# Order check first, and the tables, the row preparation and the node stage in one block without loops

### What does this kernel compute?

```python
h = relu(layernorm(x))
msg_src, msg_dst = h @ w_src + b_src, h @ w_dst
message = msg_src[edge_src] + msg_dst[edge_dst]
message = message * edge_weight * radial_mlp(edge_attr)
message = message @ w_sep + b_sep                 # 8 heads: 16 alpha, 16 value channels each
score = einsum("ehk,ahk->eh", smooth_leaky_relu(alpha), alpha_dot)
att = segment_softmax(score, edge_dst)
out = x + segment_sum(value * att, edge_dst) @ w_proj + b_proj
```

### What does the change do?

The check of the order goes into the first block, together with the loads of `x` and of the node weights. The moments, the tables, the row preparation and the node stage become one block, in which all 98 node blocks are written out and one pass of the preparation stands between every seven of them. The chunk and base tables are no longer stored and loaded again: TensorE makes them as columns by 26 products of one column. ScalarE takes the copy of the turned block and the first part; SyncE takes the stores of the node rows. The destination half of a product goes to a PSUM bank of its own; VectorE subtracts from it there and makes the second part, and GpSimd makes the third by one subtraction. The per-item values are turned on TensorE before they are stored. `rel_tab` is copied by VectorE instead of ScalarE. The edge loop and the closing stage stay as they are.

The core of the diff:

```diff
             @block.scalar
             def _(act):
+                act.dma_start(wnode[:, 0:C], w_src).then_inc(s_w, 16)
...
+                act.wait_ge(s_ein, 16)
+                act.dma_start(xs[:, 0:NB - 1, :], x[0:(NB - 1) * P, :].rearrange("(b p) c -> p b c", p=P)).then_inc(s_x, 16)
...
-                sp.dma_start(chunk_of.rearrange("(a w) -> a w", a=1), chunk_row[:, :]).then_inc(s_st, 16)
-                sp.dma_start(minus_base_of.rearrange("(a w) -> a w", a=1), minus_base[0:1, :]).then_inc(s_st, 16)
-                sp.dma_start(keep_of.rearrange("(a w) -> a w", a=1), keep[0:1, :]).then_inc(s_st, 16)
...
+            def prepass_at(b, d):
+                return (b - d) // S if b >= d and (b - d) % S == 0 and (b - d) // S < NK else None
...
             @block.sync
...
+                def store_nodes(b):
+                    sp.wait_ge(s_src, b + 1)
+                    sp.dma_start(msg_src[P * b:P * (b + 1), :], src_out[:, b % S]).then_inc(s_nst[b % S], 16)
+                    sp.wait_ge(s_p2, b + 1)
+                    sp.dma_start(msg_dst[b], dst_parts[:, b % S].rearrange("p n c -> p (n c)")).then_inc(s_nst[b % S], 16)
...
+                for b in range(NB):
+                    store_nodes(b)
+                    k = prepass_at(b, 9)
+                    if k is not None:
+                        store_rows(k)
+                sp.wait_ge(s_itc, 1)
+                sp.dma_start(per_item.rearrange("n (k p) -> (n k) p", p=P), item_lines[:, :]).then_inc(s_line, 16)
...
             @block.gpsimd
...
+                for b in range(NB):
+                    k = prepass_at(b, 0)
+                    if k is not None:
+                        gather_rows(k)
+                    pool.wait_ge(s_p1, b + 1)
+                    pool.tensor_tensor(dst_parts[:, b % S, 2], rest[:, b % 2], dst_parts[:, b % S, 1], ALU.subtract).then_inc(s_p2, 1)
...
             @block.vector
...
+                moments(0, 40)
+                dve.wait_ge(s_table, 1)
...
+                moments(40, 70)
+                dve.wait_ge(s_table, 2)
...
+                moments(70, NB)
...
+                def src_rows(b):
+                    dve.wait_ge(s_mm, b + 1)
+                    need(dve, s_nst[b % S], 32 * (b // S))
+                    dve.tensor_tensor(src_out[:, b % S], PS[2 + b % 2][:, 0:C], bsrc[:, :], ALU.add).then_inc(s_src, 1)
+                def take_rest(b):
+                    dve.wait_ge(s_p0, b + 1)
+                    need(dve, s_p2, b - 1)
+                    dve.tensor_tensor(rest[:, b % 2], PS[4 + b % 2][:, 0:C], dst_parts[:, b % S, 0], ALU.subtract).then_inc(s_rest, 1)
+                def second_part(b):
+                    dve.wait_ge(s_rest, b + 1)
+                    dve.tensor_copy(dst_parts[:, b % S, 1], rest[:, b % 2]).then_inc(s_p1, 1)
...
+                for b in range(NB):
+                    k = prepass_at(b, 4)
+                    if k is not None:
+                        item_steps(k)
+                    k = prepass_at(b, 8)
+                    if k is not None:
+                        indices(k)
+                    src_rows(b)
+                    if b > 0:
+                        second_part(b - 1)
+                    take_rest(b)
+                    if b % 8 == 6 and b // 8 < 5:
+                        steering(b // 8)
...
             @block.scalar
...
+                for b in range(NB):
+                    first_part(b)
+                    if b + 2 < NB:
+                        copy_hT(b + 2)
+                    if b + 4 < NB:
+                        norm(b + 4)
...
             @block.tensor
...
+                for n in range(2):
+                    for k in range(NK):
+                        last = pe.matmul(PS[3][:, NK * n + k:NK * n + k + 1], lhsT=begun[0:NB, P * k + 1 - n:P * (k + 1) + 1 - n], rhs=ones[0:NB, 0:1],
+                                         start=True, stop=True)
...
+                    need(pe, s_rest, b - 1)
+                    pe.matmul(PS[4 + b % 2][:, 0:C], lhsT=hT[:, b % 2, :], rhs=wnode[:, C:2 * C], start=True, stop=True)
+                    pe.matmul(PS[2 + b % 2][:, 0:C], lhsT=hT[:, b % 2, :], rhs=wnode[:, 0:C], start=True, stop=True).then_inc(s_mm, 1)
...
+                for b in range(NB):
+                    product(b)
+                    if b + 2 < NB:
+                        transpose(b + 2)
+                    k = prepass_at(b, 5)
+                    if k is not None:
+                        turn(k)
```

More of the change, by code:

```diff
@@ L171, in gnn_kernel @@
[L171 to L180, removed]
@@ L181, in gnn_kernel @@
-            s_part = ts("parts_made")
-            s_nst = [ts(f"node_stored{i}") for i in range(S)]
+            following = tb("following", [P, 1], i32)
+            steps = tb("steps", [P, EC])
+            steps_down = tb("steps_down", [P, 1])
+            ones = tb("ones_check", [P, 1])
+            count_ps = misc_ps
+            s_const = ts("constants_made")
             s_ein, s_est, s_dst = ts("dst_in"), ts("edges_stored"), ts("dst_converted")
+            s_f, s_v, s_p = ts("following_in"), ts("check_steps"), ts("check_summed")
@@ L217, in _ @@
                           allow_small_or_imprecise_dtypes=True)
[L219 to L298, removed]
-                    act.dma_start(msg_src[bass.ds(b * P, P), :], node_out[:, j % S, 0:C]).then_inc(s_nst[j % S], 16)
-                    act.dma_start(msg_dst[bass.ds(b, 1), :, :].rearrange("o p c -> p (o c)"),
-                                  dst_parts[:, j % S].rearrange("p n c -> p (n c)")).then_inc(s_nst[j % S], 16)
-                def norm(g, j):
-                    b = U * g + j
-                    need(act, s_hT, b - 1)
-                    act.activation(h[:, j % 2, :], xs[:, bass.ds(b, 1), :].rearrange("p o c -> p (o c)"), ACT.Relu,
-                                   bias=shift[:, bass.ds(b, 1)], scale=rstd[:, bass.ds(b, 1)]).then_inc(s_h, 1)
[L308 to L315, removed]
@@ L317, in _ @@
-            @block.tensor
-            def _(pe):
-                pe.wait_ge(s_const, 2)
-                pe.wait_ge(s_w, 48)
-                def transpose(g, j):
-                    b = U * g + j
-                    pe.wait_ge(s_h, b + 1)
-                    need(pe, s_hTs, b - 1)
-                    pe.transpose(PS[j % 2][:, 0:C], h[:, j % 2, :], ident[:, :]).then_inc(s_hT, 1)
-                def product(g, j):
-                    b = U * g + j
-                    pe.wait_ge(s_hTs, b + 1)
-                    need(pe, s_no, 3 * b - 5)
-                    pe.matmul(PS[2 + j % 2][:, 0:2 * C], lhsT=hT[:, j % 2, :], rhs=wnode[:, :], start=True, stop=True).then_inc(s_mm, 1)
-                    if not isinstance(b, int) or b + 2 < NB:
-                        transpose(g + (j + 2) // U, (j + 2) % U)
-                transpose(0, 0)
-                transpose(0, 1)
-                drive(pe, product, NB, U)
@@ L340, in gnn_kernel @@
-        with ExitStack() as part, nc.Block() as block:
-            def tb(name, shape, dt=f32):
-                return part.enter_context(nc.sbuf_tensor(name, shape, dt))
-            def ts(name):
-                return part.enter_context(nc.semaphore(name))
-            following = tb("following", [P, 1], i32)
-            steps = tb("steps", [P, EC])
-            steps_down = tb("steps_down", [P, 1])
-            ones = tb("ones_check", [P, 1])
-            count_ps = misc_ps
-            s_f, s_v, s_p = ts("following_in"), ts("check_steps"), ts("check_summed")
-            @block.sync
-            def _(sp):
-                sp.wait_ge(s_v, 1)
-                sp.dma_start(following[0:P - 1, :], bass.AP(tensor=dst.tensor, offset=dst.offset + EC, ap=[[EC, P - 1], [1, 1]]),
-                             allow_slow_non_contiguous=True).then_inc(s_f, 16)
@@ L360, in _ @@
                 dve.memset(following[:, :], 2 ** 24)
+                dve.memset(xs[:, NB - 1, :], 0.0)
                 dve.memset(ones[:, :], 1.0).then_inc(s_v, 1)
+                dve.wait_ge(s_ein, 16)
+                dve.tensor_copy(dst_next[:, 0:EC], dst_in[:, :]).then_inc(s_dst, 1)
                 dve.wait_ge(s_f, 16)
@@ L369, in _ @@
                 dve.tensor_scalar(unsorted[:, :], count_ps[0:1, 0:1], 0.5, None, ALU.is_gt)
+            @block.scalar
+            def _(act):
+                act.dma_start(wnode[:, 0:C], w_src).then_inc(s_w, 16)
+                act.dma_start(wnode[:, C:2 * C], w_dst).then_inc(s_w, 16)
+                act.dma_start(bsrc[:, :], spread(b_src, P)).then_inc(s_w, 16)
+                act.wait_ge(s_v, 1)
+                act.dma_start(xs[0:tail, NB - 1, :], x[(NB - 1) * P:N, :]).then_inc(s_x, 16)
+                act.wait_ge(s_ein, 16)
+                act.dma_start(xs[:, 0:NB - 1, :], x[0:(NB - 1) * P, :].rearrange("(b p) c -> p b c", p=P)).then_inc(s_x, 16)
             @block.tensor
@@ L558, in ts @@
                 return part.enter_context(nc.semaphore(name))
+            S = 7
             firsts = tb("firsts", [1, NT - 1])
```

(221 more changed lines are left out.)

234 lines of the change are left out of this document (76 added, 158 removed).

### Where does the old version spend its time?

The page is one execution under the profiler, slowest core; times in us unless marked ns, Lnnn a source line. Parts: engine busy times, 40 slices in busy tenths (PEclk is TensorE's granted clock), DMA queues, the critical chain, the costliest instruction groups (busy, mean ns, idle before and its releaser), DMA issues. The chain is left out here.

```text
span 5654.1 us, 139580 instructions
## 1 busy us (share of the span) xinstructions
PE 5189.1 (92%) x34597; PEld 3925.7 (69%) x34597; DVE 4326.0 (77%) x9063; ACT 2083.1 (37%) x4631; POOL 3750.5 (66%) x3882
## 2 busy tenths in 40 slices
PE   4505999999999999999999999999999999999966
PEld 1204777777777777777777777777777777777753
DVE  6733678887888777887788878778788878787877
ACT  1102443434343434343434343434344434343411
POOL 4535777776777667776677767777677767777714
PEclk7557999999999999999999999999999999999965
DMA  4225666666666666666666666666666666666724
GB/s 140 70 67 130 183 180 188 185 190 174 188 183 189 181 180 184 187 185 182 183 182 187 185 181 180 186 179 190 172 188 181 188 174 189 179 188 180 189 67 113
DMA packets 1089218, 964.92 MB, mean 171 GB/s; under 512 B 201291, under 2 KB 923976, under 8 KB 1088082
## 3 DMA queue, kind: packets, MB, share of 16 engines
q1 hardware_dynamic: 937327, 709.76, 45.1%
q0 software_dynamic: 108784, 223.44, 15.2%
q10 hardware_dynamic: 42290, 22.48, 1.3%
HBM read 809.08 MB, written 149.15 MB: 169 GB/s over the span
## 5 line engine op out<-in xcount | busy, mean ns | idle before, releaser
L1036 POOL DMA_INDIRECT gath<-msg_src,idx x3328 | 3484.9, 1047 | 1449.6 <-issue 973.0
L1183 ACT ACTIVATE h<-z_ps,b 128x256 f32<-128x256 f32 x832 | 394.2, 474 | 1859.8 <-PE z_ps L1241 1830.3
L1282 PE MATMUL rad_ps<-wval,hot 128*128 128x136 f32 x6656 | 945.0, 286 | 54.5 <-DVE rads L1110 28.0
L1222 ACT ACTIVATE sil<-a_ps,ba 128x512 f32<-128x512 f32 x832 | 572.0, 688 | 1048.0 <-PE a_ps L1338 1044.9
L1343 PEld LDWEIGHTS v_ps<-wv,msgT 128*128 128x128 f32 x6656 | 874.7, 192 | 43.7 <-issue 0.5
L1282 PEld LDWEIGHTS rad_ps<-wval,hot 128*128 128x128 f32 x6656 | 851.4, 195 | 72.4 <-issue 69.0
L1338 PE MATMUL a_ps<-msgT,wa 128*128 128x512 f32 x1664 | 892.1, 618 | 8.6 <-DVE msgT L1154 8.2
L1343 PE MATMUL v_ps<-wv,msgT 128*128 128x128 f32 x6656 | 878.1, 275 | 0.0
L1110 DVE SCALAR_TENSOR_TENSOR rads<-rad_ps,b,ea_bc 128x512 f32<-128x512 f32 x832 | 623.4, 749 | 279.5 <-PE rad_ps L1256 271.2
L1154 DVE TENSOR_TENSOR msgT<-xT_ps,rads 128x512 f32<-128x512 f32 x832 | 575.1, 691 | 315.1 <-PE xT_ps L1322 293.5
L1166 DVE SCALAR_TENSOR_TENSOR sil<-a_ps,sil 128x512 f32<-128x512 f32 x832 | 570.9, 686 | 225.9 <-ACT sil L1222 180.1
(11 more groups left out here) (218 smaller groups left out, 4796.5 us busy)
## 6 DMA issues: line engine op xcount, KB each, us to landing
ea_bc<-ea_rows SPq DMA_DIRECT2D x832, 256.0 KB
win<-msg_dst SPq DMA_DIRECT2D x1664, 96.0 KB
sums<-run SPq DMA_DIRECT2D x832, 136.0 KB
rel_bc<-rel_rows SPq DMA_DIRECT2D x832, 128.0 KB
attr<-in_edge_attr_t SPq DMA_DIRECT2D x1664, 32.0 KB
gath<-msg_src,idx POOLq DMA_INDIRECT x3328
msg_dst<-dst_parts ACTq DMA_DIRECT2D x98, 96.0 KB, 1.6
pen_g<-pen_rows SPq DMA_DIRECT2D x208, 32.1 KB
```

The source lines that it names most:

```text
L1036: pool.indirect_dma_start(gath[:, u, s], None, msg_src, bass.IndirectOffsetOnAxis(ap=idx[:, j // 8, at:at + 1], axis=0)).then_inc(s_gath[u ...
L1222: act.activation(sil[:, j % 8], a_ps[:, :], ACT.Silu, bias=ba[:, :]).then_inc(s_sil, 1)
L1282: last = pe.matmul(rad_ps[:, i, CE:CE + AW], lhsT=hot[:, j % 2, s], rhs=wval[:, j % 2, s].rearrange("p h k -> p (h k)"), start=(r == 0), s ...
```

### What were the times without the change?

| | before |
|---|---|
| median of 3 runs | 5656.25 us (5651.93 to 5660.81) |
| the profiled execution | 5655.85 us, span 5654.1 us |
| PE busy | 5189.1 us (92%) |
| DVE busy | 4326.0 us (77%) |
| POOL busy | 3750.5 us (66%) |
| ACT busy | 2083.1 us (37%) |
| mean granted clock of TensorE | 0.94 |
| first matmul of the edge loop | 479.69 us after the span's start |

### Faster or slower?

New time over old: 0.9681, so faster.

The changed kernel takes 5479.04 us (median of 8 runs, 5474.28 to 5487.71), the kernel before 5661.61 us on the same chip (8 runs, 5651.93 to 5669.19). The ratio is 0.9681, with a 95% interval of 0.9671 to 0.9692: 174 to 186 us less.

The account below looks back on a forecast made before the run. The prediction took mostly waiting stretches before an unchanged edge loop as the cost: opening 90, node blocks 123, passes 45, closing 20 make 278 against 483 us; 205 less, minus 12 for stalls, gives 193 us and 5463 us, range 5428 to 5508.

Parts of the forecast that it names:

- The 193 us: Whole kernel: 205 us less ahead of the edge loop (278 against 483), minus 12 us for stalls.
- The opening takes 90 us instead of 126.5: Start of the kernel: order check, moments and tables overlapped take 90 us, against 66.5 + 18.8 + 41.2 = 126.5 before.
- ScalarE waits for GpSimd ahead of its own stores, and that holds the node stage: Node stage, 1.69 us a block: ScalarE mostly waits for GpSimd's subtraction ahead of its stores; these go to SyncE.
- A block then costs 1.25 us: Node stage: TensorE at the low clock remains, product with turn 1.06 us; 1.25 us a block, 98 blocks 123 us.
- A pass between the blocks costs 3 to 4 us, what one engine holds up: Row preparation between node blocks: 3 to 4 us a pass instead of 11.8; 13 passes x 3.5 = 45 us.
- 12 us given back for stalls: Ahead of the edge loop: 12 us of the 205 us gain given back for stalls in a chain with two buffers.
- The closing takes 20 us instead of 38, because items are turned on TensorE before they are stored: Closing ahead of the edge loop: 20 us instead of 38, as items are turned on TensorE before being stored.
- The unrolled code may stall its engines: Node blocks: with passes not overlapping too, 3.9 us a block, loop start at 492 us, 5665 us; chance of slower 0.03.
- The edge loop keeps its length: Edge loop: left as it is, same length, so the end moves by as much as the loop starts earlier.
- VectorE's work on a block fall from 1.46 to 0.85 us: Node stage: VectorE's 1.46 us a block falls to about 0.85, as the turn's copy and first cast go to ScalarE.

### Why was the prediction right, and which of its terms were off?

The main cause of the gain: everything ahead of the edge loop was a row of stretches that mostly waited, and the loop now starts at 291.5 us instead of 479.7. Of these 188.2 us, 37.8 come from the opening, 136.6 from node stage and row preparation, 13.8 from the closing. With the 13 preparation passes put back behind the node blocks, and all else as changed, the edge loop started 59.0 us later (350.5 us); so overlap is 59 us of the gain. The node stage itself, by its own, took 1.03 us a block in that run instead of 1.69, which is 64.3 us over 98 blocks; the rest of the 188.2 us lies in the opening and in the passes and the closing.

The forecast was 5463 us, with the edge loop starting 193 us earlier, 278 + 12 = 290 us after the start; measured are 5479 us and 291.5 us. The 193 us were counted from 483 us, the end of the last stretch read, but the loop before started at 479.7 us: 3.3 us of the forecast gain were never there. Point by point:

- *The opening takes 90 us instead of 126.5.* It took 88.7. A step that I did not name is in it: the loop over the moments. Written out alone in the kernel before, the moments went from 35.6 to 19.1 us. How the rest divides between the earlier check and the tables that are no longer stored, no run shows.
- *ScalarE waits for GpSimd ahead of its own stores, and that holds the node stage.* Right. With the stores' issue moved to SyncE alone, ScalarE's 106.7 us of waits for GpSimd went (89.3 for the subtraction, 17.4 for the parts) and the stage fell from 163.1 to 141.8 us, 1.45 us a block, of which VectorE was busy for 137.1 us in all. Writing the stage out, by itself, took 10.9 us off it in the kernel before. No run separates the other steps that moved from one engine to another.
- *A block then costs 1.25 us.* Undisturbed blocks took 1.07 us, the very rate of TensorE's product and turn at the low clock (granted 0.50 there); I had put 0.19 us on top of the 1.06 us read for them, and undisturbed blocks have no such wait. (The row read holds the product alone; but the kernel before started its first products 69.44 and 70.51 us after the span's start, 1.07 us apart with the turn between, so the number stands.) 98 x 1.07 = 105 us instead of 123.
- *A pass between the blocks costs 3 to 4 us, what one engine holds up.* This step failed: it cost 5.9 us, 13 x 5.9 = 77 us instead of 45. GpSimd's four gathers stop the third parts for 4.7 us, VectorE stands for 3.97 of them (47.1 us in 12 waits over the stage), and its own 3.1 us for the pass come after that, one engine's hold behind the other's; the buffers cover only a part of it. With the third part moved to VectorE, so that nothing stands behind the gathers, seven blocks with a pass took 10.96 us instead of 13.42, and the edge loop started 31.2 us earlier (260.3 us; ratio 0.9625 to the kernel before, against 0.9681).
- *12 us given back for stalls.* It stood for the 32 us that the passes cost more, and the blocks' 18 us too much paid the rest: 105 + 77 = 182 us against my 123 + 45 + 12 = 180. That the sum fits so well is two errors that cancel.
- *The closing takes 20 us instead of 38, because items are turned on TensorE before they are stored.* It took 20.9 instead of 34.7 (the 38 ran to 483 us). That the turning is the reason was not tested by itself.
- *The unrolled code may stall its engines.* No sign of it: with the moments and the node stage written out alone, the kernel before started its edge loop 21.0 us earlier.
- *The edge loop keeps its length.* Not settled. From its first matmul to the first product of the closing stage it took 5003.0 us in the trace before, 5017.8 us after, and 5015 to 5035 us in the five kernels of the other runs; two of these have the stages in the order of the kernel before, and took 5015.1 and 5030.0. Single executions differ by as much as the 15 us in question. By the timed ratio 0.0319 x 5661.6 = 181 of the 188 us arrive at the end (174 to 186 by the interval); whether the missing 7 are a cost of the change or such a difference, the traces do not tell.

The forecast had VectorE's work on a block fall from 1.46 to 0.85 us, as the turn's copy and the first cast go to ScalarE. It fell to 70.6/98 = 0.72 us in the run with the passes behind the blocks, for a second reason. Groups by line on VectorE in the node stage, before (subtraction and cast of the rest):

```profile
L279 DVE TENSOR_TENSOR node_out<-node_out,dst_parts 128x128 f32<-128x128 f32 x98 | 50.7, 517 | 3.4
L277 DVE CAST dst_parts<-node_out 128x128 bf16<-128x128 f32 x98 | 36.2, 370 | 0.1
```

and the same two steps after:

```profile
L697 DVE CAST dst_parts<-rest 128x128 bf16<-128x128 f32 x98 | 22.0, 225 | 0.0
...
L693 DVE TENSOR_TENSOR rest<-misc_ps,dst_parts 128x128 f32<-128x128 f32 x49 | 13.9, 285 | 22.8 <-POOL dst_parts L581 22.6
```

The subtraction, of which one operand now comes from PSUM, takes 285 ns instead of 517, and the cast 225 instead of 370, with one GpSimd step a block instead of three. In the trace before, single subtractions ranged from 293 to 568 ns. GpSimd's work, and not the place of the operand by itself, makes the difference: where the third part was moved to VectorE and GpSimd left with the gathers, a subtraction with both operands in SBUF took 282 ns, and in the kernel before the first subtraction, ahead of GpSimd's first step, took 0.29 us. Groups by line of the kernel with the third part on VectorE:

```profile
L698 DVE TENSOR_TENSOR dst_parts<-rest,dst_parts 128x128 bf16<-128x128 f32 x98 | 27.6, 282 | 0.1
```

The Trainium skill, page "SBUF — State Buffer", section "SBUF: two separate sides", says that VectorE and GpSimd share one pair of ports under an exclusive lock, held for the whole instruction, and that VectorE needs it for two SBUF inputs or for its fast copies. The traces agree: in the kernel before, the subtraction and the cast were stretched while GpSimd worked and the copies out of PSUM beside them were not (272 to 293 ns), and both steps shrank when one input left SBUF or GpSimd's work did.

On loops, the Trainium skill, page "Runtime: NRT & Kernel Launch", section "Instruction fetch mechanics", says that a taken branch stalls its engine when the target lies outside the two pages of instructions at hand, and that this is one reason why kernels prefer to be unrolled. The direction agrees (moments 35.6 to 19.1 us written out), but no run here shows such a fetch. What the trace of the kernel before does show in the loop over the moments is register instructions, two and one for each pair (ns: shortest, median, longest):

```profile
L240 DVEq FUSED_REGOPS  x94: 46/76/117, 27.7 to 62.1; - x94
L240 DVEq ALU_OP  x47: 40/40/52, 27.9 to 62.2; - x47
```

By their medians they are 0.19 us a pair, beside 0.21 us of idle time between two pairs.

### What carries over to other kernels?

Work that only waits for transfers can be laid between the steps of a stage that does not, but price it by the holds that follow one another, and not by one engine's work: here VectorE stood for 3.97 us and then worked for 3.1, and a pass cost 5.9 us instead of the 3.5 forecast. An engine that both issues gathers and stands in the chain (here GpSimd: 4.7 us a pass) stops its neighbours as soon as the buffers between them are full, two blocks here. Moving the short step off the engine that issues started the edge loop 31.2 us earlier. Seven buffers instead of two, together with later steps and stores of the passes, started it 11.7 us later, with new waits for stores and gathered rows; what deeper buffers do alone was not run. And an engine's queue runs in order: a store behind a slow engine's semaphore, put on an engine in the chain, makes that engine wait too (106.7 us here).

### What did the runs show of the hardware that was not expected?

- Short instructions in a loop of two: a pair of moments takes 0.74 us in the loop (0.53 us of work, 0.21 us before the next pair) and two take 0.39 us written out (19.04 us for 98).
- The granted clock follows how TensorE is fed. In one pass of the changed kernel two matmuls took 0.64 us at 197.16 (granted clock 0.50) and 0.39 us at 198.22 (0.97), after blocks without a wait, and 0.77 us at 202.66, behind 3.94 us without work (0.50 in the 4.2 us from there). Over the node stage it was 0.54 of full speed before, 0.63 after and 0.94 with the passes behind the blocks; the two levels are 1.2 and 2.4 GHz.
- With the blocks alone at a granted clock of 0.94, 1.03 us a block is close to what SyncE needs to issue two stores, 0.43 + 0.45 us and about 0.05 us ahead of each, and VectorE and ScalarE waited there for those stores (21.9 and 12.0 us). So the stores are probably the next limit of this stage; no run tested it.
